# Final sums of a decoder layer split by token tiles: five on VectorE with x in PSUM, three on ScalarE and GpSimd

## The chip, the cores and the metric

The kernel runs on one core of one Trainium2 chip. The metric is the device time of one execution in microseconds (us), lower is better; the median of several executions is compared. A core has a matrix engine (TensorE, PE), a vector engine (VectorE, DVE), a scalar engine (ScalarE, ACT), a general engine (GpSimd, POOL) and a sync engine (SyncE, SP) that here only starts transfers. Each engine works through its own queue in order and waits on semaphores that others raise.

## The reference, cut to what matters

The reference is one decoder layer on x of 16 x 64 x 256 values (1024 tokens, 256 channels): self-attention, cross-attention, and a mixture of 16 experts of which each token uses 4, beside a shared expert. Only the end of the last part matters here:

```
h = jax.nn.silu(jnp.einsum('td,edh->teh', xf, w1)) * jnp.einsum('td,edh->teh', xf, w3)
y = jnp.einsum('teh,ehd,te->td', h, w2, cw)
z = jax.nn.silu(xf @ sw1) * (xf @ sw3) @ sw2
return (y + z).reshape(b, s, d)
...
x = x + _L0_ffn_ref(...)
```

cw holds four weights per token, one for each of its experts, and zeros elsewhere. So the last step for a token is x + z plus four weighted rows of 256 values.

## The kernel before

Tokens lie on the 128 partitions, in NT = 8 tiles of 128 tokens; `X` ("x" in the rows below) is an SBUF tensor of 128 x 8 x 256 fp32 that holds the residual, and at the end x + z. `qkv_phase` computes and rotates queries, keys and values; `attention_phase` holds all the rest, with one hand-written program per engine.

In its last part the kernel does not compute every expert for every token. It sorts the 4096 pairs (token, expert) into NB = 47 blocks of 128 rows of one expert each. For every block POOL gathers the rows from DRAM (L929), PE transposes and multiplies them, ACT and DVE split the operands into a high and a low part (L1110, L1120, L1472, L1479), ACT copies the result of 128 x 256 out of PSUM (`rows_ready`, L1126), and POOL scatters it to the DRAM tensor `expert_rows` (`rows_out`, L935). Row number r * 1024 + token of that tensor is the result for the token's expert of rank r, r from 0 to 3.

The final sums follow. SP loads `expert_rows` rank by rank (L868), 1024 KB per rank, into the SBUF tensor `ranked_rows` (`YL`), as soon as the scatters that the rank needs have landed: rank 0 waits for all blocks but the last three, rank 3 for all. DVE then makes four passes over the 8 tiles (L1505): `x = ranked_rows * g_weight + x`, one scalar_tensor_tensor of 128 x 256 per rank and tile, 32 in all, where `g_weight` (`wk`) has one weight per token and rank. The tile's sum of the rank before must be finished first, which is a wait on `s_fin`. SP stores the result in four transfers of two tiles (L872), 256 KB each, when rank 3 has been added to both of its tiles, and waits for their landing before the program ends.

PE, ACT and POOL have nothing after their last block. The PSUM banks named `ps_outT`, `ps_y` (transposed rows) and `ps_x_queries` (transposed gated values) are last read by DVE at L1479 and L1472.

Of the kernel before, what the change touches and what calls it, by code (L numbers as in the profile page):

```python
# [17 lines left out]
ALU = mybir.AluOpType  # L18
# [4 lines left out]
B, SEQ, D = 16, 64, 256  # L23
T = B * SEQ
NT = T // P
# [22 lines left out]
TOPK, TOPG = 4, 2  # L48
# [7 lines left out]
NB = (TOPK * T + E * (P - 1)) // P  # L56
# [5 lines left out]
def slot(e):  # L62
    return (E - 1 - e) * SLOT
# [7 lines left out]
def bc(ap, axis, n):  # L71

    a = ap.unsqueeze(axis)
    shape = list(a.shape)
    shape[axis] = n
    return a.broadcast_to(shape)
# [104 lines left out]
class Chain:  # L181
# [5 lines left out]
    def then(self, ins):  # L187
        ins.then_inc(self.sem, 1)
        self.n += 1
        self.eng.wait_ge(self.sem, self.n)  # L190
# [37 lines left out]
def expert_high(nc, act, com, e):  # L228

    act.wait_ge(com.s_raw[e % 8], 16 * (e // 8 + 1))  # L230
    nc.scalar.copy(com.W[:, slot(e):slot(e) + W_E], com.raw[e][:]).then_inc(com.s_whi, 1)
# [304 lines left out]
def attention_phase(nc, com, X, QR, KR, V, ident, staged, kept, s_first, s_qk, s_vb, s_wo, mask, ident_b, d, tab, rows,  # L536
# [11 lines left out]
    with ExitStack() as ctx:  # L548
        k = Kit(nc, ctx)
# [57 lines left out]
        wk = late("g_weight", [P, NT, TOPK])  # L607
# [42 lines left out]
        YL = com.ranked[:].rearrange("p (k t d) -> p k t d", k=TOPK, t=NT)  # L650
# [8 lines left out]
        ps_v = [ps_xs, ps_xo]  # L659
        ps_a, ps_b, ps_h, ps_x = [ps_s[0], ps_xs], [ps_s[1], ps_xo], [ps_p, ps_xq], [ps_o, ps_y]  # L660
        ps_z, ps_m = ps_x
        logits = ps_m[:, 0:NT * E]
        counts = ps_m[:, NT * E:(2 * NT + 1) * E].rearrange("p (t e) -> p t e", e=E)
        inverse = ps_m[:, (2 * NT + 1) * E:(2 * NT + 1) * E + NBC]
# [79 lines left out]
        b_xlo = k.sem("b_rows_T_lo")  # L744
# [5 lines left out]
        f_hlo = k.sem("f_gated_T_lo")  # L750
        f_down = k.sem("f_down")
        b_y = k.sem("b_rows_ready")
        b_out = [k.sem(f"b_rows_out{i}") for i in range(3)]
        s_yl = [k.sem(f"e_ranked{r}") for r in range(TOPK)]
        s_fin = k.sem("e_combined")
        s_out = k.sem("e_out")
        block = ctx.enter_context(nc.Block())

# [39 lines left out]
        @block.sync  # L798
        def _(sp):
            stage_q(sp, QR, Q[0], 0, s_qk[0], range(1, 2))  # L800
            stage_v(sp, V, VB[0], 0, s_vb[0])
            stage_q(sp, QR, Q[1], 1, s_qk[1])
            sp.wait_ge(s_vzero, 1)
            stage_v(sp, V, VB[1], 1, s_vb[1])
            sp.wait_ge(s_vsb, NT - N_VE)
            sp.dma_start(WX[:], d["wx"]).then_inc(x_w, 16)
            ctx_d = d["ctx"].rearrange("(t p) c -> p t c", p=P)

            def context(t, r, n):

                if not isinstance(n, int) or n:
                    sp.wait_ge(x_kv, n)
                sp.dma_start(C[:, r, :], ctx_d[:, bass.ds(t, 1), :].rearrange("p o d -> p (o d)")
                             ).then_inc(x_c[r], 16)

            def two_tiles(i):
                for r in range(2):
                    sp.wait_ge(s_scores, 8 * i + 4 * r - 4)
                    stage_q(sp, QR, Q[r], 2 * i + r, s_qk[r])
                    stage_k(sp, KR, KB[r], 2 * i + r, s_qk[r])  # L820
                    context(2 * i + r - 2, r, 0 if isinstance(i, int) else 2 * i + r - 3)
                    sp.wait_ge(s_pv, 8 * i + 4 * r - 4)
                    stage_v(sp, V, VB[r], 2 * i + r, s_vb[r])

            two_tiles(1)
            with sp.Fori(2, NT // 2) as i:
                two_tiles(i)
            for t in (NT - 2, NT - 1):
                context(t, t % 2, t - 1)
            sp.dma_start(gate, d["gate"]).then_inc(f_gate, 16)  # L830
            sp.dma_start(consts[:], d["consts"]).then_inc(s_const, 16)
            sp.dma_start(bias[:], d["bias"].partition_broadcast(P)).then_inc(s_const, 16)

            def expert(e):
                sp.dma_start(com.raw[e][:], d["experts"][e]).then_inc(com.s_raw[e % 8], 16)

            sp.wait_ge(s_y, NUN)
            sp.dma_start(com.shared_raw[0][:], d["shared"][:, 0:UP_S]).then_inc(com.s_sh[0], 16)
            sp.dma_start(com.shared_raw[1][:], d["shared"][:, UP_S:UP_S + DN_S]).then_inc(com.s_sh[1], 16)
            for e in range(EARLY):  # L840
                expert(e)

            def send(g):
                tiles = com.groups[g]
                sp.wait_ge(f_xn, tiles.stop)
                sp.dma_start(tab[tiles.start * P:tiles.stop * P, :].rearrange("(t p) d -> p t d", p=P), xns[g]
                             ).then_inc(com.s_tab, 16)

            send(0)
            send(1)  # L850
            sp.wait_ge(x_norm, NT)
            sp.wait_ge(f_glo, 1)
            for e in range(EARLY, 8):
                expert(e)
            send(2)
            sp.wait_ge(com.s_tab, 48)
            for j in range(3):
                sp.wait_ge(b_in[j], 16)
            for e in range(8, 12):
                expert(e)  # L860
            sp.wait_ge(f_down, NT)
            for e in range(12, E):
                expert(e)
            for r in range(TOPK):
                landed = NB - (TOPK - 1) + r
                for j in range(3):
                    sp.wait_ge(b_out[j], 16 * len(range(j, landed, 3)))
                sp.dma_start(YL[:, r, :, :], rows[r * T:(r + 1) * T, :].rearrange("(t p) d -> p t d", p=P)  # L868
                             ).then_inc(s_yl[r], 16)
            for q in range(4):  # L870
                sp.wait_ge(s_fin, (TOPK - 1) * NT + 2 * (q + 1))
                sp.dma_start(out_d[:, 2 * q:2 * q + 2, :], X[:, 2 * q:2 * q + 2, :]).then_inc(s_out, 16)  # L872
            sp.wait_ge(s_out, 64)

        @block.gpsimd
        def _(pool):
# [49 lines left out]
            def rows_in(b):  # L926
                if b >= ring:
                    pool.wait_ge(b_xT, b - ring + 1)
                nc.gpsimd.indirect_dma_start(  # L929
                    out=row_slots[b % ring], out_offset=None, in_=tab,  # L930
                    in_offset=bass.IndirectOffsetOnAxis(ap=src_i[:, 1, b:b + 1], axis=0)).then_inc(b_in[b % ring], 16)
# [13 lines left out]
            for b in range(NB):  # L945
                rows_out(b)
                if b + ring < NB:
                    rows_in(b + ring)

        @block.scalar  # L950
        def _(act):
# [178 lines left out]
            for i in range(NB + 2):  # L1130
                if i < NB:
                    silu(i)
                if 1 <= i <= NB:
                    h_high(i - 1)
                if i >= 2:
                    rows_ready(i - 2)
                if i + 2 < NB:
                    x_high(i + 2)
                if 8 + i < E:
                    expert_high(nc, act, com, 8 + i)  # L1140

        @block.vector
        def _(dve):
# [153 lines left out]
            def weight_low(e):  # L1297
                expert_low(nc.vector, dve, com, e, com.s_wlo)
# [92 lines left out]
            for t in range(NT):  # L1391
                last = nc.vector.max(top[:, t, :], msk[:, t, :])
            then(last)
            then(nc.vector.memset(top[:, :, TOPK:8], MASKED))
            for t in range(NT):
                last = nc.vector.match_replace(left[:, t, :], top[:, t, :], msk[:, t, :], -MASKED)
# [36 lines left out]
            for c in range(NT // 2):  # L1433
                part = slice(2 * c * TOPK, 2 * (c + 1) * TOPK)
# [50 lines left out]
            for i in range(NB + 1):  # L1485
                if i < NB:
                    gated(i)
                if i >= 1:
                    h_low(i - 1)
                if i + 2 < NB:  # L1490
                    x_low(i + 2)
                if DVE_FIRST + i < E:
                    weight_low(DVE_FIRST + i)
                if i == E:
                    then(nc.vector.tensor_tensor(by_rank, oh[:], bc(sc[:], 2, TOPK), ALU.mult))
                    then(nc.vector.tensor_reduce(wk[:], by_rank, AX.X, ALU.add))
                    then(nc.vector.tensor_reduce(wsum[:, 0, :], wk[:], AX.X, ALU.add))
                    then(nc.vector.reciprocal(wsum[:, 1, :], wsum[:, 0, :]))
                    then(nc.vector.tensor_tensor(wk[:], wk[:], bc(wsum[:, 1, :], 2, TOPK), ALU.mult))
            for r in range(TOPK):  # L1500
                for t in range(NT):
                    dve.wait_ge(s_yl[r], 16)
                    if r:
                        dve.wait_ge(s_fin, (r - 1) * NT + t + 1)
                    nc.vector.scalar_tensor_tensor(X[:, t, :], YL[:, r, t, :], wk[:, t, r:r + 1], X[:, t, :],  # L1505
                                                   ALU.mult, ALU.add).then_inc(s_fin, 1)

        @block.tensor
        def _(pe):
# [466 lines left out]
```

## Time and profile before

| | |
|---|---|
| runs | 466.94, 468.86, 470.52 us, median 468.86 |
| profiled execution | 469.47 us, of which 467.7 us is the span from first to last instruction |
| busy share of the span | PE 85%, DVE 73%, POOL 46%, ACT 42% |
| granted TensorE clock | 0.948 of full speed as a mean |
| last scatter issued by POOL | 446.54 us |
| final sums on DVE | 449.55 us to about 465.1 us |
| stores issued by SP | 462.73 us to about 465.5 us |

The profile gives for each engine the time in which it worked, for each group of equal instructions the count and the mean, and for each idle stretch what ended it. All times within the execution count from the start of the span. Everything the change touches lies in the last 25 us.

### The profile page before, as it was taken

Reading aid. Unit: us, or ns where it says so; the run is one execution under the profiler, and the core shown is the slowest. Engines: PE = TensorE matmul, PEld = TensorE weight load, DVE = VectorE, ACT = ScalarE, POOL = GpSimd, SP = SyncE. Lnnn points to the kernel's source line nnn. Section 1 sums busy time; section 2 is a strip of 40 time slices with the busy share of each in tenths; the row PEclk is TensorE's granted clock in tenths of the full one; section 3 lists DMA queues with packets and bytes.
Section 4 is the critical chain, followed back from the end, with each engine's and each line's share of the span. In section 5 each row is a group of like instructions: output and inputs, shape, how many; then the busy total and the mean of one; then the engine's idle time right before and its main releaser. Section 6 shows DMA issues by size and latency. Waiting matters only on the chain.

```text
span 467.7 us, 8382 instructions
## 1 busy us (share of the span) xinstructions
PE 395.3 (85%) x2515; PEld 347.1 (74%) x2515; DVE 343.7 (73%) x733; ACT 194.4 (42%) x468; POOL 215.0 (46%) x204
## 2 busy tenths in 40 slices
PE   1999997989999999999985697897988799988900
PEld 1788885789989898898873476786866788987800
DVE  6999998677788878898777789787965543443437
ACT  2211132343555464564554343345933354544500
POOL 4399995124323133231322100062888777777620
PEclk9999998999999999999998759899999899999975
DMA  5443204745525244110134260039222233223277
GB/s 146 135 144 81 69 28 91 164 119 128 119 60 116 60 107 102 47 33 0 43 111 197 72 233 1 0 114 406 67 79 89 94 100 99 75 66 84 57 219 230
DMA packets 39715, 48.92 MB, mean 105 GB/s; under 512 B 22172, under 2 KB 30751, under 8 KB 39424
## 3 DMA queue, kind: packets, MB, share of 16 engines
q1 hardware_dynamic: 35168, 38.10, 28.3%
q0 software_dynamic: 4512, 10.37, 7.7%
q8 instruction: 19, 0.31, 0.3%
q14 instruction: 16, 0.13, 0.1%
HBM read 29.57 MB, written 8.26 MB: 81 GB/s over the span
## 4 chain that ended last, share of the span: by engine, by line
PE 44%; DVE 20%; issue 6%; POOL 6%; DMA 4%; ACT 2%; DVEq 0%; ACTq 0%; POOLq 0%
PE ps_scores L1527 5%; PE ps_outT L1549 4%; DMA expert_rows<-rows_out,row_target 3%; PE ps_scores L124 2%; PE ps_y L124 2%; PE ps_y L125 2%; PE ps_y L126 2%; PE ps_x_scores L124 2%; POOL expert_rows L935 2%; PE ps_scores L126 2%; PE ps_scores L125 2%; PE ps_probsT L1537 2%; DVE x L1505 2%; PE ps_x_scores L126 2%; PE ps_x_scores L125 2%
## 5 line engine op out<-in xcount | busy, mean ns | idle before, releaser
L880 POOL TENSOR_TENSOR probabilities<-probabilities,row_inv 128x512 f32<-128x512 f32 x32 | 33.5, 1046 | 105.2 <-DVE row_inv L1191 105.2
L935 POOL DMA_INDIRECT expert_rows<-rows_out,row_target x47 | 50.5, 1074 | 24.1 <-issue 13.7
L954 ACT ACTIVATE probabilities<-probabilities 128x512 f32<-128x512 f32 x32 | 20.2, 632 | 60.2 <-DVE probabilities L1183 60.2
L124 PE MATMUL ps_y<-wo_hi,out_T_hi 128*128 128x256 f32 x128 | 40.2, 314 | 0.0
L929 POOL DMA_INDIRECT rows_in<-token_rows,row_source x17 | 19.1, 1123 | 45.0 <-DVE row_source L1443 40.1
L125 PE MATMUL ps_y<-wo_lo,out_T_hi 128*128 128x256 f32 x128 | 36.0, 282 | 0.0
L126 PE MATMUL ps_y<-wo_hi,out_T_lo 128*128 128x256 f32 x128 | 36.0, 281 | 0.0
L1527 PEld LDWEIGHTS ps_scores<-k_blocks,q_tile 128*128 128x128 f32 x256 | 34.2, 194 | 1.6
L1549 PE MATMUL ps_outT<-probs_T,v_blocks 128*128 128x256 f32 x128 | 33.8, 386 | 1.3 <-DVE out_T_lo L1160 1.3
L1527 PE MATMUL ps_scores<-k_blocks,q_tile 128*128 128x128 f32 x256 | 33.9, 276 | 0.0
L1160 DVE TENSOR_TENSOR out_T_lo<-ps_outT,out_T_hi 128x512 fp32r<-128x512 f32 x32 | 22.0, 688 | 15.5 <-ACT out_T_hi L967 15.4
L1179 DVE TENSOR_REDUCE row_max<-ps_scores 128x8 f32<-128x512 f32 x32 | 22.0, 687 | 12.4 <-PE ps_scores L1527 12.2
L1479 DVE TENSOR_TENSOR rows_T_lo<-ps_outT,rows_T_hi 128x256 fp32r<-128x256 f32 x24 | 10.2, 424 | 25.3 <-ACT rows_T_hi L1110 25.1
L1479 DVE TENSOR_TENSOR rows_T_lo<-ps_y,rows_T_hi 128x256 fp32r<-128x256 f32 x23 | 9.7, 423 | 24.0 <-ACT rows_T_hi L1110 24.0
L124 PEld LDWEIGHTS ps_y<-wo_hi,out_T_hi 128*128 128x128 f32 x128 | 24.3, 190 | 2.7 <-issue 2.3
L1549 PEld LDWEIGHTS ps_outT<-probs_T,v_blocks 128*128 128x128 f32 x128 | 21.8, 190 | 4.3 <-issue 2.2
L125 PEld LDWEIGHTS ps_y<-wo_lo,out_T_hi 128*128 128x128 f32 x128 | 24.3, 190 | 0.4
L126 PEld LDWEIGHTS ps_y<-wo_hi,out_T_lo 128*128 128x128 f32 x128 | 24.3, 190 | 0.0
L474 DVE TENSOR_TENSOR q_tile<-ps_transposed,cos_sin 128x1024 f32<-128x1024 f32 x20 | 23.6, 1215 | 0.5 <-PE ps_transposed L126 0.4
L124 PE MATMUL ps_scores<-experts,rows_T_hi 128*128 (+1 forms) x48 | 17.8, 371 | 6.9 <-DVE rows_T_lo L1479 3.6
L1183 DVE TENSOR_TENSOR probabilities<-ps_scores,row_max 128x512 f32<-128x512 f32 x32 | 22.1, 692 | 1.1
L238 DVE TENSOR_TENSOR experts<-expert_raw,experts 128x1216 fp32r<-128x1216 f32 x16 | 22.6, 1415 | 0.0
(327 smaller groups left out, 1314.8 us busy)
## 6 DMA issues: line engine op xcount, KB each, us to landing
expert_raw<-in_experts SPq DMA_DIRECT2D x16, 608.0 KB, 6.9
q_tile<-q_rotated SPq DMA_DIRECT2D x64, 128.0 KB, 2.4
ranked_rows<-expert_rows SPq DMA_DIRECT2D x4, 1024.0 KB, 7.0
w_raw<-in_wqk SPq DMA_DIRECT2D x10, 256.0 KB, 2.8
wo_raw<-in_wo SPq DMA_DIRECT2D x2, 1024.0 KB, 5.1
k_blocks<-k_rotated SPq DMA_DIRECT2D x64, 32.0 KB, 1.9
v_blocks<-v SPq DMA_DIRECT2D x32, 64.0 KB, 2.2
x<-in_x SPq DMA_DIRECT2D x4, 256.0 KB, 3.7
```

Of the source, the lines that this page charges most:

```text
L124: pe.matmul(out, w[0][w_sl], x[0][x_sl], start=first, stop=False)
L125: pe.matmul(out, w[0][w_sl], x[1][x_sl], start=False, stop=False)
L126: return pe.matmul(out, w[1][w_sl], x[0][x_sl], start=False, stop=last)
L238: ops.tensor_tensor(com.W[:, lo], com.raw[e][:], as_f32(com.W[:, hi]), ALU.subtract).then_inc(sem, 1)
L474: last = nc.vector.tensor_tensor(pr[a].rearrange("p m (b s) -> p m b s", s=SEQ), bc(ps[:, a, :].rearrange("p (b s) -> p b s", s=SEQ), 1, 2 ...
L880: nc.gpsimd.tensor_tensor(e, e, bc(ri[:, q % 4, :], 2, SEQ), ALU.mult).then_inc(s_norm, 1)
L935: nc.gpsimd.indirect_dma_start(out=rows, out_offset=bass.IndirectOffsetOnAxis(ap=dst_i[:, b:b + 1], axis=0), in_=yb[:, b % 3, :], in_offse ...
L1160: nc.vector.tensor_tensor(lo, ps_o[:].rearrange("p (c s) -> p c s", s=SEQ), as_f32(hi), ALU.subtract).then_inc(s_olo, 1)
L1179: nc.vector.tensor_reduce(mx[:, r % 2, :], part, AX.X, ALU.max).then_inc(s_max, 1)
L1183: nc.vector.tensor_tensor(EX[:, r % 4, :, :].rearrange("p x (g s) -> p (x g) s", g=2), part, bc(mx[:, r % 2, :], 2, SEQ), ALU.subtract).th ...
L1527: last = nc.tensor.matmul(ps_s[r % 2][:, x * P:(x + 1) * P], Q[ring][:, gh, m0:m0 + P], KB[ring][:, gh, s, b, :], start=False, stop=x == 3)
L1549: last = nc.tensor.matmul(ps_o[:, x * 2 * P:(x + 1) * 2 * P], VB[ring][:, b, 2 * x + gh, :], PT[:, q % 2, x, :], start=True, stop=True)
```

## The change

The 8 token tiles are divided. For tiles 0 to 4 (`mine` = 5), ACT first copies x from SBUF into PSUM (`sum_at`, 256 columns each in `ps_outT`, `ps_y` and `ps_x_queries`); DVE adds ranks 0 to 2 there, in place, and writes rank 3's sum to `X` in SBUF. For tiles 5 to 7, ACT multiplies the loaded rows by their weight in place (SBUF to SBUF), and POOL adds them to `X` (SBUF, both inputs). DVE has 20 instructions instead of 32; ACT gets 5 copies and 12 multiplications, POOL 12 additions. Three semaphores are new: `s_in` (copies done), `s_scaled` (rows multiplied), `s_finp` (POOL's sums). The four stores are of 2, 2, 1 and 3 tiles instead of four times 2; the last waits for POOL.

```diff
+        sum_at = [ps_x[t // 2][:, (t % 2) * D:(t % 2 + 1) * D] for t in range(4)] + [ps_h[1][:, 0:D]]
+        mine = len(sum_at)
...
-            for q in range(4):
-                sp.wait_ge(s_fin, (TOPK - 1) * NT + 2 * (q + 1))
-                sp.dma_start(out_d[:, 2 * q:2 * q + 2, :], X[:, 2 * q:2 * q + 2, :]).then_inc(s_out, 16)
+            for part in (slice(0, 2), slice(2, 4), slice(4, mine)):
+                sp.wait_ge(s_fin, (TOPK - 1) * mine + part.stop)
+                sp.dma_start(out_d[:, part, :], X[:, part, :]).then_inc(s_out, 16)
+            sp.wait_ge(s_finp, TOPK * (NT - mine))
+            sp.dma_start(out_d[:, mine:NT, :], X[:, mine:NT, :]).then_inc(s_out, 16)
...
+            for r in range(TOPK):
+                for t in range(mine, NT):
+                    pool.wait_ge(s_scaled, r * (NT - mine) + t - mine + 1)
+                    if r:
+                        pool.wait_ge(s_finp, (r - 1) * (NT - mine) + t - mine + 1)
+                    nc.gpsimd.tensor_tensor(X[:, t, :], YL[:, r, t, :], X[:, t, :], ALU.add).then_inc(s_finp, 1)
...
+            act.wait_ge(b_xlo, NB)
+            act.wait_ge(f_hlo, NT + NB)
+            for t in range(mine):
+                last = nc.scalar.copy(sum_at[t], X[:, t, :])
+            last.then_inc(s_in, 1)
+            for r in range(TOPK):
+                act.wait_ge(s_yl[r], 16)
+                for t in range(mine, NT):
+                    nc.scalar.mul(YL[:, r, t, :], YL[:, r, t, :], wk[:, t, r:r + 1]).then_inc(s_scaled, 1)
...
+            dve.wait_ge(s_in, 1)
             for r in range(TOPK):
-                for t in range(NT):
+                for t in range(mine):
                     dve.wait_ge(s_yl[r], 16)
                     if r:
-                        dve.wait_ge(s_fin, (r - 1) * NT + t + 1)
-                    nc.vector.scalar_tensor_tensor(X[:, t, :], YL[:, r, t, :], wk[:, t, r:r + 1], X[:, t, :],
-                                                   ALU.mult, ALU.add).then_inc(s_fin, 1)
+                        dve.wait_ge(s_fin, (r - 1) * mine + t + 1)
+                    nc.vector.scalar_tensor_tensor(X[:, t, :] if r == TOPK - 1 else sum_at[t], YL[:, r, t, :],
+                                                   wk[:, t, r:r + 1], sum_at[t], ALU.mult, ALU.add).then_inc(s_fin, 1)
```

The end of DVE's queue in the kernel before; L1466 and L1472 belong to the last blocks, L1505 is the final sums:

```order
L1466 TENSOR_TENSOR gated<-ps_x_scores,silu 128x176
L1472 TENSOR_TENSOR gated_T_lo<-ps_probsT,gated_T_hi 128x256
L1466 TENSOR_TENSOR gated<-ps_scores,silu 128x176
L1472 TENSOR_TENSOR gated_T_lo<-ps_x_queries,gated_T_hi 128x256
L1472 TENSOR_TENSOR gated_T_lo<-ps_probsT,gated_T_hi 128x256
L1505 SCALAR_TENSOR_TENSOR x<-ranked_rows,g_weight,x 128x256 x32
L548 UNCONDITIONAL_BRANCH
```

The end of DVE's queue in the changed kernel, rank 2 and rank 3 (ranks 0 and 1 read like rank 2):

```order
L1528 SCALAR_TENSOR_TENSOR ps_outT<-ranked_rows,g_weight,ps_outT 128x256 x2
L1528 SCALAR_TENSOR_TENSOR ps_y<-ranked_rows,g_weight,ps_y 128x256 x2
L1528 SCALAR_TENSOR_TENSOR ps_x_queries<-ranked_rows,g_weight,ps_x_queries 128x256
L1528 SCALAR_TENSOR_TENSOR x<-ranked_rows,g_weight,ps_outT 128x256 x2
L1528 SCALAR_TENSOR_TENSOR x<-ranked_rows,g_weight,ps_y 128x256 x2
L1528 SCALAR_TENSOR_TENSOR x<-ranked_rows,g_weight,ps_x_queries 128x256
L548 UNCONDITIONAL_BRANCH
```

A pass has five instructions instead of eight, and one of a rank's inputs, for ranks 0 to 2 also the output, is in PSUM.

The end of ACT's queue before, from the last silu on (L1126 copies a block's result out of PSUM):

```order
L1115 ACTIVATE silu<-ps_scores 128x176
L1120 CAST gated_T_hi<-ps_x_queries 128x256
L1126 COPY rows_out<-ps_scores 128x256
L1120 CAST gated_T_hi<-ps_probsT 128x256
L1126 COPY rows_out<-ps_x_out 128x256
L1126 COPY rows_out<-ps_scores 128x256
L548 UNCONDITIONAL_BRANCH
```

And in the changed kernel, from its last two L1126 copies (now L1139) on:

```order
L1139 COPY rows_out<-ps_x_out 128x256
L1139 COPY rows_out<-ps_scores 128x256
L1157 COPY ps_outT<-x 128x256 x2
L1157 COPY ps_y<-x 128x256 x2
L1157 COPY ps_x_queries<-x 128x256
L1162 ACTIVATE ranked_rows<-ranked_rows,g_weight 128x256 x12
L548 UNCONDITIONAL_BRANCH
```

Nothing of the old work is moved: the five copies and twelve multiplications are put behind it. POOL's queue grows in the same way, by twelve additions behind its last scatter. No activation table load is added on ACT.

## Rows read from the trace of the kernel before

**Rows 1.** The page: busy time and share of each engine over the span

```profile
PE 395.3 (85%) x2515; PEld 347.1 (74%) x2515; DVE 343.7 (73%) x733; ACT 194.4 (42%) x468; POOL 215.0 (46%) x204
```

**Rows 2.** Timeline of the tail: start us, us, engine, line, what, count [idle before]

```profile
443.94 8.79 SPq L868 DMA_DIRECT2D ranked_rows<-expert_rows  x4
...
445.10 0.37 ACT L1126 COPY rows_out<-ps_scores 128x256 f32<-128x256 f32 x1 [0.63 <-PE ps_scores L126]
...
446.54 0.99 POOL L935 DMA_INDIRECT expert_rows<-rows_out,row_target  x1 [0.30 <-issue]
449.55 3.25 DVE L1505 SCALAR_TENSOR_TENSOR x<-ranked_rows,g_weight,x 128x256 f32<-128x256 f32 x8 [5.61 <-DMA ranked_rows<-expert_rows]
455.49 9.59 DVE L1505 SCALAR_TENSOR_TENSOR x<-ranked_rows,g_weight,x 128x256 f32<-128x256 f32 x24 [2.69 <-DMA ranked_rows<-expert_rows]
462.73 2.75 SPq L872 DMA_DIRECT2D out<-x  x4
```

**Rows 3.** The chain that ended last, from 443 us: start us, us, what

```profile
445.25 4.55 DMA expert_rows<-rows_out,row_target
449.80 5.66 DMA ranked_rows<-expert_rows
...
458.66 0.49 DVE x L1505
...
461.83 0.10 DVE x L1505
```

**Rows 4.** Timeline of SP from 450.3 us and from 451 us: start of the last two rank loads

```profile
450.28 2.44 SPq L868 DMA_DIRECT2D ranked_rows<-expert_rows  x2
...
450.91 1.81 SPq L868 DMA_DIRECT2D ranked_rows<-expert_rows  x1
```

**Rows 5.** DMA view, issues at 450.28 us and at 450.91 us: KB each, us to landing

```profile
ranked_rows<-expert_rows SPq DMA_DIRECT2D x1, 1024.0 KB, 8.2
...
ranked_rows<-expert_rows SPq DMA_DIRECT2D x1, 1024.0 KB, 10.5
```

**Rows 6.** Windows of 1 us; last three columns: granted clock, DMA share, GB/s

```profile
458.00:459.00 1.00, 0.00 (x0) 0.00 (x0) 1.00 (x3) 0.00 (x0) 0.00 (x0) 0.50 1.10 349
460.00:461.00 1.00, 0.00 (x0) 0.00 (x0) 1.00 (x3) 0.00 (x0) 0.00 (x0) 0.50 0.67 210
463.00:464.00 1.00, 0.00 (x0) 0.00 (x0) 1.00 (x4) 0.00 (x0) 0.00 (x0) 0.50 0.35 123
464.00:465.00 1.00, 0.00 (x0) 0.00 (x0) 1.00 (x3) 0.00 (x0) 0.00 (x0) 0.50 0.99 324
466.00:467.00 1.00, 0.00 (x0) 0.00 (x0) 0.00 (x0) 0.00 (x0) 0.00 (x0) 0.50 0.81 278
```

**Rows 7.** Tile x from 400 us: engine, op, count: ns min/median/max, first and last start

```profile
L1505 DVE SCALAR_TENSOR_TENSOR x<-ranked_rows,g_weight,x x32: 476/480/486, 449.5 to 464.6; 128x256 f32<-128x256 f32 x32
L872 SPq DMA_DIRECT2D out<-x x4: 372/375/378, 462.7 to 465.1; - x4
```

**Rows 8.** Timeline of DVE at 114 us: a PSUM and an SBUF input, back to back

```profile
114.19 0.42 DVE L1168 TENSOR_TENSOR k_rotated<-ps_y,x 128x256 f32<-128x256 f32 x1
114.52 0.41 DVE L1169 TENSOR_TENSOR x<-ps_y,x 128x256 f32<-128x256 f32 x1
114.85 0.68 DVE L1179 TENSOR_REDUCE row_max<-ps_scores 128x8 f32<-128x512 f32 x1
```

**Rows 9.** ACT and POOL groups by form: count, busy us, mean ns, idle before

```profile
L423 ACT CAST wo_hi<-wo_raw 128x512 fp32r<-128x512 f32 x8 | 4.9, 618 | 0.0
L880 POOL TENSOR_TENSOR probabilities<-probabilities,row_inv 128x512 f32<-128x512 f32 x32 | 33.5, 1046 | 105.2 <-DVE row_inv L1191 105.2
```

**Rows 10.** Timeline at 41 us to 45 us: POOL additions beside DVE work

```profile
41.51 1.30 POOL L411 TENSOR_TENSOR q_rotated<-q_tile 128x512 f32<-128x512 f32 x1
41.67 1.23 DVE L474 TENSOR_TENSOR v_blocks<-ps_transposed,cos_sin 128x1024 f32<-128x1024 f32 x1 [0.26 <-POOL q_rotated L412]
...
43.94 0.68 DVE L449 TENSOR_TENSOR wv_lo<-w_raw,wv_hi 128x512 fp32r<-128x512 f32 x1
44.11 1.68 POOL L411 TENSOR_TENSOR q_rotated<-v_blocks,rope_products 128x512 f32<-128x512 f32 x1
```

**Rows 11.** DMA view, whole span: KB each, median us to landing

```profile
out<-x SPq DMA_DIRECT2D x4, 256.0 KB, 2.2
...
token_rows<-q_rotated SPq DMA_DIRECT2D x1, 512.0 KB, 2.9
...
token_rows<-q_rotated SPq DMA_DIRECT2D x1, 256.0 KB, 2.4
```

More of the change, by code:

```diff
@@ L754, in attention_phase @@
         s_yl = [k.sem(f"e_ranked{r}") for r in range(TOPK)]
+        s_in = k.sem("e_sums_in_psum")
         s_fin = k.sem("e_combined")
+        s_scaled = k.sem("e_scaled")
+        s_finp = k.sem("e_combined_by_pool")
         s_out = k.sem("e_out")
```

## The prediction, written before the changed kernel ran

> **What bounds the kernel now.** I read the page's table of busy shares first [rows 1], then the timeline of the last 25 us [rows 2], the chain of waits that ended last [rows 3], SP's timeline with the landing times of its loads [rows 4, 5], and windows of one microsecond [rows 6]. Over the whole span PE is the busiest with 85%, which says nothing about this change: PE has finished when the final sums begin. The question is what holds the last 20 us.
>
> The tail reads as follows [rows 2]. POOL issues its last scatter at 446.54 us. DVE makes its pass for rank 0 from 449.55, eight instructions in 3.25 us, then stands idle for 2.69 us until rank 1's load has landed. From 455.49 it works without a gap, 24 instructions in 9.59 us, so 9.59 / 24 = 0.40 us from one to the next (each lasts 0.48 us [rows 7] and overlaps its successor). The first store is issued at 462.73; the four issues take 2.75 us and each 0.38 [rows 2, 7], so the last is at 462.73 + 2.75 - 0.38 = 465.1, and the span ends at 467.7.
>
> A DVE busy without a gap looks like the bound, and a third of its instructions leave it. But the loads run just as long. Rank 2's was issued at 450.28 and took 8.2 us, rank 3's at 450.91 and took 10.5 us [rows 4, 5]: they land at about 458.5 and 461.4. While they run, the windows show 349 GB/s and all transfer engines taken, and the stream thins out only between 460 and 461 [rows 6]. The chain puts DVE's start on rank 2 at 458.66 and on rank 3 at 461.83 [rows 3], 0.2 and 0.4 us after the landings. So in the three last passes DVE keeps pace with the transfers (8 x 0.40 = 3.2 us of work against 3.0 us per load), and is at the end only 0.4 us behind. Nothing in the change lets a load start earlier: ranks 1 to 3 are released by scatters, rank 1 at 449.80 [rows 3]. **Only what comes after 461.4 us can shrink**: 467.7 - 461.4 = 6.3 us, of which DVE's last pass is 3.7 with its lag, the last store with the program's end 2.6.
>
> **The change part by part.** The sums below are against the profiled execution (469.47 us, its span of 467.7 and 1.8 around it), which lies 0.6 us above the median of the runs, 468.86.
>
> *ACT's five copies into PSUM.* They start when ACT's last copy is done, 445.10 + 0.37 = 445.5 [rows 2]. A 128x512 cast from SBUF takes 0.62 us [rows 9]; I cost a 128x256 one at 0.4 us, above half of that. Five take 2.0 us and end at 447.5. Rank 0 lands at 449.5, so the cover is 2.0 us. Cost nothing; without cover 2.0 us, and even then only rank 0's pass is late, which has 2.69 us of idle time behind it.
>
> *Ranks 0 to 2 on DVE.* Five instructions of 0.40 us are 2.0 us against 3.0 us between landings, so DVE is idle when rank 3 lands. Even at 0.58 us each the pass would fit. Gain nothing beyond the lag of 0.4 us, since the loads set the pace.
>
> *Rank 3 on DVE.* The pace is not shown for this instruction with PSUM. Two neighbours bound it: the present one, SBUF twice, 0.40 us, and two tensor_tensors that read PSUM and SBUF, which start at 114.19 and 114.52, with the next at 114.85, so 0.33 us [rows 8]. I take 0.40 for the sum, as the operation is the same, and 0.33 as the lower end. From 461.44: second tile done at 461.44 + 0.40 + 0.48 = 462.3, fourth at 463.1, fifth at 463.5. Before, the first store went out at 462.73; now at 462.35 (462.2 at the lower end).
>
> *Rank 3 on ACT and POOL.* ACT starts its first multiplication at 461.44 and ends at 461.85; its next two (about 0.3 us apart, by the part of a cast that is not fixed) run ahead of POOL. POOL's addition of 128x256 is not in the trace. Half of L880's mean is 0.52 us [rows 9], a lower bound since something is fixed in each. Half of the slowest 128x512 addition, 1.68 us [rows 10], is 0.84 us, the upper bound. I take 0.60, nearer to the ops that run undisturbed (1.04 and 1.30 us for twice the size). Three additions from 461.9 end at 463.7 (463.5 to 464.4). For ranks 1 and 2, 0.45 + 3 x 0.60 = 2.25 us stays under the 3.0 us between loads, so POOL carries no arrears into rank 3; that holds up to 0.85 us.
>
> The Trainium skill, "GPSIMD Engine Reference", section on engine selection, advises VectorE for an elementwise addition, since GpSimd is some two times slower with two inputs. Twice DVE's pace would be 0.80 us per addition, inside the bounds above; the sum would then end 0.6 us later than mine.
>
> *The stores.* With 0.38 us per issue the stores go out at 462.35, 463.1, 463.5 and 463.9 (the last waits for POOL, 463.7, and for SP itself). The last carries 384 KB instead of 256. Stores of 256 KB take 2.2 us; the step from 256 to 512 KB cost 0.5 us on another tensor [rows 11], so I add 0.25: 463.9 + 2.45 = 466.35 against 465.1 + 2.2 = 467.3 before. By latency the gain is about 0.95 us.
>
> But the stores are nearly bound by bandwidth too: from 463.6 the windows show 324 and, at the end, 278 GB/s [rows 6], and 1 MB takes 3.2 us so. If they cannot go faster, the end moves only as the first store does, by 0.4 us. The gain lies **between 0.4 and 1.0 us; I take 0.7**. Profiled execution 469.47 - 0.7 = 468.8; median 468.86 - 0.7 = **468.2 us**.
>
> **Rivals.**
>
> *A. The DVE work removed was all on the path (faster).* DVE is in the chain for nearly all of the last 12 us. Nine instructions fewer in ranks 1 to 3 would give 9 x 0.40 = 3.6 us, twelve 4.8 us: 464.1 to 465.3 us. Against it stand the landings at 458.5 and 461.4. They would have to be misread, or the transfers be held up by DVE; the 349 GB/s under a busy DVE speak against that. Chance 4%.
>
> *B. The sums of POOL are the new end (no change).* The last store is late when POOL takes longer than I think: by my figures the gain is used up when POOL ends at 467.3 - 2.45 = 464.85, at (464.85 - 461.9) / 3 = 0.98 us per addition. With 0.80 to 1.0 us the time is 468.4 to 468.9. Speaks for it: no POOL addition of this size is shown. Chance 17%.
>
> *C. DVE and POOL shut each other out (slower).* The trace shows this once: beside DVE's L449, which reads two SBUF tensors and runs until 44.62, POOL's addition takes 1.68 us, while one beside L474, which reads PSUM and SBUF, takes 1.30 [rows 10]. If DVE's new instruction (PSUM, SBUF rows, and SBUF weights as scalars) also shut POOL out, each rank would cost the sum of both, 5 x 0.40 + 3 x 0.60 = 3.8 us, against 3.0 us per load: from 455.5 three ranks end at 466.9, the last store lands at 469.35 instead of 467.3, 2.1 us slower: 470.9 us. It decides when that sum passes 3.3 us or so. The L474 row, where both instructions beside each other take 1.2 to 1.3 us and neither is stretched, speaks against it. The Trainium skill, "SBUF — State Buffer", section "Who interferes with whom", says a VectorE instruction with two SBUF inputs contends with a GpSimd one that reads SBUF, and one with at most one SBUF input does not; by that rule rival C falls, and both rows of the trace agree. Whether weights per partition count as an input no row here shows. Chance 8%.
>
> *D. Something outside the tail moves by a microsecond or more*, as the three programs' queues differ in length and code. The trace shows no place for it; the first 445 us have the same instructions in the same order. Chance 8%, either sign.
>
> **How the numbers follow.** The forecast (0.3 to 1.2 us faster) has 63%. A gives faster; forecast, B, C and most of D lie within 1% (4.7 us), which is about what a measurement of this kernel can tell from no change. So faster by over 1%: 0.04, within 1%: 0.92, slower by over 1%: 0.04 (the worse part of D, and C if its price is doubled). The runs of before spread by 1.8 us around their middle, more than any term here, so the range is 468.2 - 1.8 = 466.4 to 468.2 + 1.8 = 470.0. It leaves out A and C (12%) and part of D.
>
> **What would show it.** In the profile of the changed kernel: rank 3's load still lands about 11.6 us after rank 1's issue; DVE idle for about 1 us before each of the passes for ranks 2 and 3, ended by the load; POOL's additions at about 0.6 us, and its last done about 2.3 us after the landing; first store 0.9 us after the landing, the last 2.4 us. A first store earlier by 0.4 us with an unmoved end would say that bandwidth takes the rest. POOL additions of 0.8 us or more, or DVE's of over 0.5 us beside them, would speak for B or C. The prediction is wrong if rank 3 lands before 460 us (A), or if DVE is still adding rank 2 when it lands.

## The result and the profile after

The changed kernel is slower: 472.89 us as the median of its runs (470.36 to 477.5), against 466.94 for the kernel before in the same sessions; ratio 1.0109, 95% interval 1.0056 to 1.0161, so 2.6 to 7.5 us more (about 5). The slowest run, 477.5, is more than 1.5% above the fastest and is left out of the ratio. The profiled execution took 476.16 us with a span of 474.3 us, 3.3 us above the median. The prediction was 468.2 us within 466.4 to 470.0, with 4% for slower by over 1%: it missed.

The page of the changed kernel, the row of busy times (as in [rows 1]):

```profile
PE 393.0 (83%) x2500; PEld 345.2 (73%) x2515; DVE 338.3 (71%) x721; ACT 200.4 (42%) x485; POOL 224.5 (47%) x216
```

DVE (VectorE) lost 5 us of work, ACT gained 6 and POOL 9.5. The timeline of the tail, with the same columns as [rows 2]:

```profile
449.02 0.98 POOL L942 DMA_INDIRECT expert_rows<-rows_out,row_target  x1 [0.30 <-issue]
...
460.72 0.88 DVE L1528 SCALAR_TENSOR_TENSOR ps_outT<-ranked_rows,g_weight,ps_outT 128x256 f32<-128x256 f32 x2 [1.15 <-DMA ranked_rows<-expert_rows]
...
463.64 1.31 ACT L1162 ACTIVATE ranked_rows<-ranked_rows,g_weight 128x256 f32<-128x256 f32 x3 [1.61 <-DMA ranked_rows<-expert_rows]
463.64 0.87 DVE L1528 SCALAR_TENSOR_TENSOR x<-ranked_rows,g_weight,ps_outT 128x256 f32<-128x256 f32 x2 [0.86 <-DMA ranked_rows<-expert_rows]
464.22 2.10 POOL L961 TENSOR_TENSOR x<-ranked_rows,x 128x256 f32<-128x256 f32 x3 [0.82 <-ACT ranked_rows L1162]
464.43 0.87 DVE L1528 SCALAR_TENSOR_TENSOR x<-ranked_rows,g_weight,ps_y 128x256 f32<-128x256 f32 x2
464.54 1.70 SPq L877 DMA_DIRECT2D out<-x  x3
465.21 0.47 DVE L1528 SCALAR_TENSOR_TENSOR x<-ranked_rows,g_weight,ps_x_queries 128x256 f32<-128x256 f32 x1
466.35 0.39 SPq L879 DMA_DIRECT2D out<-x  x1
```

Up to here it is what the prediction describes: DVE and ACT start rank 3 at its landing (463.6), the first store follows 0.9 us later, POOL is done at 466.32 and the last store goes out at 466.35. (That all of this lies some 2.2 us later than before comes from ahead of the tail: the last scatter is at 449.02 here and at 446.54 in [rows 2]. It isn't put down to the change, since the changed kernel with one instruction more, experiment 3, has it at 445.22, and a kernel with the old sums, experiment 1, at 444.05.)

The last store is issued at 466.35, but the span ends at 474.3. SP's waits after 440 us (us in total, times, longest) show where it stands, first before, then after:

```profile
SPq L548 <- DMA out<-x: 1.8, 1, 1.8
SPq L548 <- PEq L548: 0.2, 1, 0.2
```

```profile
SPq L548 <- PEq L548: 5.1, 1, 5.1
SPq L548 <- DMA out<-x: 2.3, 1, 2.3
```

SP waits 2.3 us for the last store, as foreseen, and then 5.1 us more at L548, the end of the program, where the engines meet. PE is named, but PE's last work is over 20 us old. The instructions of that line tell who was late (queue, kind, count, ns min/median/max, start). Before:

```profile
L548 ACTq DRAIN  x1: 403/403/403, 445.1 to 445.1; - x1
L548 POOLq DRAIN  x1: 9257/9257/9257, 446.0 to 446.0; - x1
L548 DVEq DRAIN  x1: 2911/2911/2911, 462.2 to 462.2; - x1
L548 SPq DRAIN  x1: 7/7/7, 467.4 to 467.4; - x1
```

After:

```profile
L548 POOLq EVENT_SEMAPHORE  x2: 17/17/17, 474.1 to 474.2; - x2
...
L548 ACTq DRAIN  x1: 1332/1332/1332, 463.6 to 463.6; - x1
L548 DVEq DRAIN  x1: 1670/1670/1670, 464.1 to 464.1; - x1
L548 POOLq DRAIN  x1: 9106/9106/9106, 465.0 to 465.0; - x1
L548 SPq DRAIN  x1: 7/7/7, 469.2 to 469.2; - x1
```

Every engine ends with a drain, which for ACT and DVE ends with their last instruction. POOL's does not. Before, it ran from 446.0 to 446.0 + 9.26 = 455.3 us, that is 7.8 us beyond the last scatter (447.53), under the sums and seen by nobody. After, POOL's last instruction ends at 466.32, the drain at 465.0 + 9.1 = 474.1: 7.8 us again, and nothing lies beside it but 2.8 us of stores. The end lies 474.1 - 469.1 = 5.0 us behind the landing of the last store. Counted from the landing of rank 3, which takes out the 2.2 us from ahead of the tail, the span ends 474.3 - 463.6 = 10.7 us later here and 6.3 us later before: 4.4 us of loss, inside the interval above.

The trace of before had a second instance to compare, the end of the first phase (L316), ahead of any transfer issued by POOL:

```profile
L316 POOLq DRAIN  x1: 3754/3754/3754, 72.8 to 72.8; - x1
```

There the drain ends at 76.55 us, 0.03 us after POOL's last addition, which began at 74.81 and took 1.71. So the 7.8 us do not come with every drain of POOL where the engines meet. This led to the theory that the drain is long because POOL issued transfers of its own (94 in this kernel), and to these rivals: that the sums themselves (PSUM accumulation, ScalarE's part, GpSimd against VectorE) cost the time.

### The profile page after: what moved, and what is told of

Same layout as the page of the kernel before. It is cut to its first block, busy times and chain, and to the rows that moved or that the text cites. A ratio compares the mean times of both kernels' runs of the same rounds, so it can differ in the third digit from the quotient of the medians.

```text
span 474.3 us, 8386 instructions
## 1 busy us (share of the span) xinstructions
PE 393.0 (83%) x2500; PEld 345.2 (73%) x2515; DVE 338.3 (71%) x721; ACT 200.4 (42%) x485; POOL 224.5 (47%) x216
## 4 chain that ended last, share of the span: by engine, by line
PE 44%; DVE 18%; issue 8%; POOL 6%; DMA 4%; ACT 2%; POOLq 0%; ACTq 0%; DVEq 0%; SPq 0%
PE ps_scores L1550 5%; PE ps_outT L1572 4%; PE ps_scores L124 2%; DMA expert_rows<-rows_out,row_target 2%; PE ps_y L124 2%; PE ps_x_scores L124 2%; PE ps_y L125 2%; PE ps_y L126 2%; PE ps_scores L125 2%; PE ps_scores L126 2%; PE ps_probsT L1560 2%; PE ps_x_scores L126 2%; PE ps_x_scores L125 2%; POOL expert_rows L942 1%; DVE probabilities L1205 1%
## 5 line engine op out<-in xcount | busy, mean ns | idle before, releaser
L942 POOL DMA_INDIRECT expert_rows<-rows_out,row_target x47 | 51.7, 1101 | 26.9 <-ACT rows_out L1139 14.1
L124 PE MATMUL ps_x_scores<-experts,rows_T_hi 128*128 x46 | 17.5, 380 | 9.5 <-DVE rows_T_lo L1501 4.8
L1139 ACT COPY rows_out<-ps_x_out 128x256 f32<-128x256 f32 x23 | 8.6, 374 | 34.3 <-DMA expert_rows<-rows_out,row_target 32.8
```

The costliest lines, as they stand in the source:

```text
L124: pe.matmul(out, w[0][w_sl], x[0][x_sl], start=first, stop=False)
L942: nc.gpsimd.indirect_dma_start(out=rows, out_offset=bass.IndirectOffsetOnAxis(ap=dst_i[:, b:b + 1], axis=0), in_=yb[:, b % 3, :], in_offse ...
```

## The experiments

**1 and 2. The kernel before with one tiny instruction on POOL.** One memset behind the last scatter, late as in this diff, or early, with `pool.wait_ge(s_fin, 1)`:

```diff
                 if b + ring < NB:
                     rows_in(b + ring)
+            pool.wait_ge(s_fin, TOPK * NT)
+            nc.gpsimd.memset(ones[:, 0:1], 1.0)
```

> The kernel before with one more instruction: a memset of one column of a constant tile on GpSimd, behind its last scatter, which waits until all 32 sums on VectorE are done (about 465.1 us). Nothing is left out. Theory (the drain at the program's end takes GpSimd 7.8 us from its last instruction on, once it has issued its own transfers): the drain ends near 465.2 + 7.8 = 473.0 us instead of 455.3, and the span is 473.2 us, 5.5 us longer than before (1.2%). Rival (the loss of the changed kernel comes from the sums themselves, GpSimd against VectorE, or from what lies ahead of the tail): a memset of one column costs 0.1 us that lies beside the stores, so no change.

> The same memset on GpSimd in the kernel before, but it waits only for the first of the 32 sums (about 450.0 us). Nothing is left out. Theory of the drain: it ends near 450.1 + 7.8 = 457.9 us, under the stores that end at 467.3: no change against before (within 0.3 us of span in the tail), although the instruction is the same as in the run with the late memset. Rival (an instruction on GpSimd behind its transfers costs by itself, wherever it stands): slower by the same amount as there.

Measured: late, ratio 1.0132 (1.009 to 1.0175), 4 to 8 us slower, from four runs; early, 0.9989 (0.9967 to 1.0011), no change. POOL's last row and its drain, in the late kernel:

```profile
462.28 0.10 POOL L950 MEMSET ones<- 128x1 bf16 x1 [17.25 <-DVE x L1507]
```

```profile
L548 POOLq DRAIN  x1: 7874/7874/7874, 462.3 to 462.3; - x1
```

and in the early one:

```profile
448.10 0.10 POOL L950 MEMSET ones<- 128x1 bf16 x1 [2.47 <-DVE x L1507]
```

```profile
L548 POOLq DRAIN  x1: 7874/7874/7874, 448.1 to 448.1; - x1
```

The same 0.1 us instruction, 7.8 us of drain behind it both times; only its place decides whether they show. SP's last wait, late and then early:

```profile
SPq L548 <- PEq L548: 5.7, 1, 5.7
```

```profile
SPq L548 <- PEq L548: 0.2, 1, 0.2
```

The late kernel waits 5.5 us longer where the engines meet, the size that was expected (its whole tail lies some 2.5 us earlier than in [rows 2], so its span of 470.4 us is below the 473.2 of the expectation). With nothing of the sums changed, a loss of the changed kernel's size is there.

**3. The changed kernel with an early drain.**

```diff
                 if b + ring < NB:
                     rows_in(b + ring)
+            nc.gpsimd.drain()
```

> The changed kernel with an explicit drain on GpSimd between its last scatter and its first addition. Nothing is left out. Theory A (the long drain is a debt of the transfers that GpSimd issued, paid once): the explicit drain takes 7.8 us from the last scatter, until about 455 to 457 us, delays the additions of rank 0, which may push those of rank 3 by up to 1.5 us, and the drain at the end is then short, under 0.5 us: span 3 to 5 us shorter than the changed kernel's. Theory B (every drain of GpSimd behind such transfers takes 7.8 us): the explicit one is paid in the idle time and the one at the end takes 7.8 us again: the changed kernel's time, or up to 1.5 us more.

> The changed kernel with the early drain once more, with more rounds, beside the one with the split load, since its interval against before reached almost to no change (0.9944 to 0.9998). Theory: without the drain at the end the change saves what I had forecast, 0.4 to 1.0 us, 0.1% to 0.2%: ratio 0.997 to 0.999. If the time at the end were not all the drain's, the ratio would be 1 or more.

Measured: 0.9971 (0.9944 to 0.9998) against before, and in the second series 1.0008 (0.9975 to 1.0041). The loss is gone; whether a gain is left the two series don't settle. The second ratio lies, by itself, on the side that the expectation gives to a time at the end which is not all the drain's; its interval reaches to both sides. Its profile speaks against that: POOL's drain ends at 462.0 + 1.4 = 463.4, ahead of the last store's landing at 466.1, and the engines meet at 466.2. POOL in the first profile:

```profile
445.22 0.98 POOL L942 DMA_INDIRECT expert_rows<-rows_out,row_target  x1 [0.30 <-issue]
454.06 6.18 POOL L962 TENSOR_TENSOR x<-ranked_rows,x 128x256 f32<-128x256 f32 x9 [7.85 <-issue]
460.71 2.09 POOL L962 TENSOR_TENSOR x<-ranked_rows,x 128x256 f32<-128x256 f32 x3 [0.48 <-ACT ranked_rows L1163]
```

```profile
L548 POOLq DRAIN  x1: 1394/1394/1394, 461.5 to 461.5; - x1
```

The explicit drain holds POOL for 7.85 us behind the last scatter, in time in which it has little to do. The last addition ends at 462.80 and the final drain at 462.9. It is a debt that is paid once (theory A). Counted from the landing of rank 3, the span ends 465.9 - 460.1 = 5.8 us later, against 10.7 in the changed kernel and 6.3 before. The arrears were smaller than I had feared: nine additions in one go end at 460.24, rank 3's start at 460.71 with ScalarE's first product.

**4. The changed kernel without POOL's part.** VectorE adds what ScalarE has multiplied, and POOL's loop is taken out:

```diff
+                for t in range(mine, NT):
+                    dve.wait_ge(s_scaled, r * (NT - mine) + t - mine + 1)
+                    if r:
+                        dve.wait_ge(s_finp, (r - 1) * (NT - mine) + t - mine + 1)
+                    nc.vector.tensor_tensor(X[:, t, :], YL[:, r, t, :], X[:, t, :], ALU.add).then_inc(s_finp, 1)
```

> The changed kernel without GpSimd's part: ScalarE still multiplies the rows of tiles 5 to 7 and VectorE adds them (tensor_tensor, SBUF), after its five tiles in PSUM. Nothing is left out. Theory of the drain: GpSimd's drain ends at 455 us as before, so the loss of the changed kernel is gone; VectorE has 32 instructions again at 0.33 to 0.40 us, so the time is that of before, within 0.5 us of the tail. Rival (PSUM accumulation or ScalarE's part costs the time): as slow as the changed kernel, 1.1% over before.

Measured: 0.9977 (0.995 to 1.0005), no difference from before that can be told, so PSUM accumulation and ScalarE's twelve multiplications do not cost what the changed kernel lost. It also shows how near VectorE's own work comes to the loads' pace: with 32 instructions again, it still waits 0.34 us for the load of rank 2, while for rank 3, which ScalarE starts on at 458.89, it comes from its work on rank 2 without a gap, some 0.07 us later:

```profile
455.99 0.88 DVE L1522 SCALAR_TENSOR_TENSOR ps_outT<-ranked_rows,g_weight,ps_outT 128x256 f32<-128x256 f32 x2 [0.34 <-DMA ranked_rows<-expert_rows]
...
457.95 1.09 DVE L1528 TENSOR_TENSOR x<-ranked_rows,x 128x256 f32<-128x256 f32 x3
458.96 0.86 DVE L1522 SCALAR_TENSOR_TENSOR x<-ranked_rows,g_weight,ps_outT 128x256 f32<-128x256 f32 x2
```

**5. x left in SBUF (rival C turned round).** The early drain is kept, and VectorE's five tiles read and write SBUF only:

```diff
-                    nc.vector.scalar_tensor_tensor(X[:, t, :] if r == TOPK - 1 else sum_at[t], YL[:, r, t, :],
-                                                   wk[:, t, r:r + 1], sum_at[t], ALU.mult, ALU.add).then_inc(s_fin, 1)
+                    nc.vector.scalar_tensor_tensor(X[:, t, :], YL[:, r, t, :],
+                                                   wk[:, t, r:r + 1], X[:, t, :], ALU.mult, ALU.add).then_inc(s_fin, 1)
```

> The changed kernel with the early drain on GpSimd and with x left in SBUF for VectorE's five tiles, so that each of its instructions has two SBUF inputs, as in the kernel before, beside GpSimd's additions. ScalarE's copies into PSUM stay, unused. Nothing else is left out. If VectorE and GpSimd shut each other out with two SBUF inputs (as the stretched addition beside L449 suggests), an addition on GpSimd grows from 0.73 us to about 1.1 us or VectorE's step from 0.40 us to 0.7 us or more, the work of a rank becomes the sum of both, 5 x 0.40 + 3 x 0.69 = 4.1 us against 3.0 us per load, and the last store goes out 2 to 4 us later than with x in PSUM: the tail from the landing of rank 3 to the end grows by that. If they don't, the times of both stay as with x in PSUM and the time is that of the run with the early drain.

Measured: 1.0073 (1.0049 to 1.0097) against before, 3.4 us slower, where the same kernel with x in PSUM (experiment 3) had 0.9971 and 1.0008.

```profile
448.75 2.07 DVE L1529 SCALAR_TENSOR_TENSOR x<-ranked_rows,g_weight,x 128x256 f32<-128x256 f32 x5 [5.68 <-DMA ranked_rows<-expert_rows]
...
454.50 10.23 POOL L962 TENSOR_TENSOR x<-ranked_rows,x 128x256 f32<-128x256 f32 x12 [7.85 <-issue]
...
454.57 11.63 DVE L1529 SCALAR_TENSOR_TENSOR x<-ranked_rows,g_weight,x 128x256 f32<-128x256 f32 x15 [3.75 <-DMA ranked_rows<-expert_rows]
```

Rank 0's five run alone at 0.40 us a step. POOL steps by 10.23 / 12 = 0.85 us instead of 0.69. Of VectorE's fifteen, twelve run beside POOL and three behind its last addition, at 0.40 us again, so the mean of 11.63 / 15 = 0.78 us is a mixture; beside POOL it too takes some 0.86 us a step. One of each takes some 0.85 us where alone they take 0.40 and 0.69: much longer than either, though less than the sum of both, 1.09. Rank 3 is started at 460.91 by ScalarE and VectorE ends at 466.20, 5.3 us later, against 2.0 us with x in PSUM; the last store is issued at 466.79, 5.9 us after the landing, against 2.7. These 3.2 us are the price, inside the 2 to 4 us expected. The Trainium skill says so in "SBUF — State Buffer", section "Who interferes with whom": two SBUF inputs on VectorE contend with a GpSimd instruction that reads SBUF. Of holding x in PSUM the same rule says that it avoids this, and the trace agrees: with one input in PSUM VectorE's step is 0.39 us beside POOL, with the weights read from SBUF all the same.

**6. The drain alone.** A kernel of its own that only copies x: the layer is left out, GpSimd issues N gathers, waits for their landing and for the store, and does one memset.

```diff
+            for n in range(N):
+                if n >= 4:
+                    pool.wait_ge(s_g[n % 4], 16 * (n // 4))
+                nc.gpsimd.indirect_dma_start(
+                    out=got[:, n % 4, :], out_offset=None, in_=d["x"],
+                    in_offset=bass.IndirectOffsetOnAxis(ap=ids[:, 0:1], axis=0)).then_inc(s_g[n % 4], 16)
...
+            pool.wait_ge(s_o, 16)
+            nc.gpsimd.memset(one[:], 1.0)
```

> A kernel of its own, for the drain alone: it copies x to the output by SyncE and leaves out the whole layer. GpSimd issues no transfer, waits for the store and does one memset. Theory (the long drain belongs to transfers issued by GpSimd): the drain at the end lasts under 0.5 us after the memset. Rival (it belongs to the end of the program): 7.8 us.

> The same small kernel, layer left out, with one indirect gather issued by GpSimd at the start, which has landed long before the memset. If the drain has a fixed price once there was such a transfer: 7.8 us after the memset. If it is a price per transfer (94 were issued in the large kernel, 7.8 us): about 0.1 us.

> The same small kernel, layer left out, with 32 indirect gathers by GpSimd. Fixed price: 7.8 us after the memset, as with one gather. Price per transfer: 32 / 94 x 7.8 = 2.7 us.

POOL's drain behind the memset with N = 0, 1 and 32, one execution each:

```profile
L16 POOLq DRAIN  x1: 163/163/163, 11.4 to 11.4; - x1
```

```profile
L16 POOLq DRAIN  x1: 258/258/258, 11.4 to 11.4; - x1
```

```profile
L16 POOLq DRAIN  x1: 2798/2798/2798, 45.0 to 45.0; - x1
```

It is a price per transfer: 95 ns for the first, (2798 - 258) / 31 = 82 ns for each further one. For 94 transfers 163 + 94 x 82 = 7871 ns; the kernel with the late memset showed 7874. (Each of these drains is recorded from about the start of the memset on, so 0.1 us of it is the memset's.) With N = 32 the memset starts as soon as the last gather has landed, but a longer rest does not lower the price: the late memset came after 17.25 us without work on POOL, the early one after 2.47, both with 7874 ns. And with N = 0 the drain at the end of a program is short, so the 7.8 us don't belong to the program's end as such.

**7. A try for more: rank 3's load cut in two.** On top of the early drain, first the rows that ScalarE and GpSimd take:

```diff
-                sp.dma_start(YL[:, r, :, :], rows[r * T:(r + 1) * T, :].rearrange("(t p) d -> p t d", p=P)
-                             ).then_inc(s_yl[r], 16)
+                src = rows[r * T:(r + 1) * T, :].rearrange("(t p) d -> p t d", p=P)
+                if r < TOPK - 1:
+                    sp.dma_start(YL[:, r, :, :], src).then_inc(s_yl[r], 16)
+                else:
+                    sp.dma_start(YL[:, r, mine:NT, :], src[:, mine:NT, :]).then_inc(s_ylp, 16)
+                    sp.dma_start(YL[:, r, 0:mine, :], src[:, 0:mine, :]).then_inc(s_yl[r], 16)
...
-                act.wait_ge(s_yl[r], 16)
+                act.wait_ge(s_yl[r] if r < TOPK - 1 else s_ylp, 16)
```

> The changed kernel with the early drain, and rank 3's load cut in two: first the rows of tiles 5 to 7 (ScalarE and GpSimd), then those of tiles 0 to 4. Nothing is left out. Expected: the first part lands about 1.8 us ahead of the second; GpSimd, which works off its arrears from the drain until shortly before the old landing, starts rank 3 some 0.4 us earlier and is done about 2.2 us after the last landing instead of 2.7, so the last store goes out 0.4 to 0.5 us earlier and the tail is 0.3 to 0.5 us shorter than in the run with the early drain alone; against before 0.3% to 0.4% faster. Rival (the stores are bound by their transfers from the first on): the end does not move against the early drain alone.

Measured: 1.0000 (0.9969 to 1.0031), nothing gained against before. In its profile, one execution, POOL is done as early as expected, 2.25 us after VectorE's start on rank 3 instead of 2.67, but the last store does not go out earlier with it. POOL and SP with the split load:

```profile
458.52 8.24 POOL L967 TENSOR_TENSOR x<-ranked_rows,x 128x256 f32<-128x256 f32 x12 [7.86 <-issue]
465.41 1.70 SPq L882 DMA_DIRECT2D out<-x  x3
467.16 0.45 SPq L884 DMA_DIRECT2D out<-x  x1
```

SP with the early drain alone:

```profile
461.03 1.71 SPq L877 DMA_DIRECT2D out<-x  x3
462.83 0.40 SPq L879 DMA_DIRECT2D out<-x  x1
```

POOL ends at 466.76, but SP is busy with the issue of the third store, that of VectorE's fifth tile, until 465.41 + 1.70 = 467.11, and issues the last at 467.16: 2.65 us after VectorE's start on rank 3 (464.51), against 2.70 with the early drain alone (462.83 - 460.13). That is the reason in this profile, and neither the expectation nor its rival named it: the last store waits for SP's issues as soon as POOL is faster, and its transfer takes 2.7 us in both kernels.

No version beats the kernel before by an amount that these runs can show.

## Why the prediction was wrong, step by step

- **What bounds the tail: right.** Rank 3's load did, with VectorE 0.4 us behind. After the change VectorE idles 1.15 and 0.86 us ahead of ranks 2 and 3, ended by the loads, as forecast ("about 1 us"), and rank 3 lands 11.5 us after rank 1's load is issued (452.10 to 463.64), as forecast (11.6).
- **ACT's five copies: right.** They end at 449.4, 2.3 us ahead of rank 0's landing. One costs 0.37 to 0.38 us, at steps of 0.30, where I took 0.4.
- **VectorE's instruction with PSUM: right at 0.40 us**, the upper of the two neighbours, with 0.48 us each.
- **POOL's addition: mis-sized.** I took 0.60 us; it is 0.73, in steps of 0.69, inside my bounds (0.52 to 0.84). POOL is done 2.7 us after the landing, not 2.3: 0.3 us by its three additions, 0.1 us by ScalarE's first product, which takes 0.49 us where I took 0.41. The last store leaves at +2.7 instead of +2.45. The rule of the Trainium skill quoted with it ("GPSIMD Engine Reference", section on engine selection: GpSimd some two times slower than VectorE with two inputs) would have given 0.80 us, because I doubled the pace of VectorE's weighted sum, of which 0.69 is 1.7 times (0.69 / 0.395). The plain addition on VectorE, three in 1.09 us in experiment 4 with 0.42 us each, steps by 0.34 us, and against that the trace agrees: 0.69 / 0.34 = 2.0 times. (Rival B gives additions of 0.80 us as 468.4 us and the sentence on that rule makes the time 0.6 us longer than 468.2; the first counts from the gain by latency, 0.95 us, the second from the 0.7 us taken.)
- **The stores, 0.4 to 1.0 us gained: the lower end.** From the landing of rank 3 to that of the last store, where the drain has no part: before 467.3 - 461.4 = 5.9 us, with the early drain 465.5 - 460.1 = 5.4 us, in the changed kernel 469.1 - 463.6 = 5.5 us. Of the 0.95 us by latency POOL's later end takes 0.25, and the last store of 384 KB another 0.25, as it takes 2.7 us to land and not 2.45:

```profile
out<-x SPq DMA_DIRECT2D x1, 384.0 KB, 2.7
```

- **The step that failed** is in the first part: "of which DVE's last pass is 3.7 with its lag, the last store with the program's end 2.6". I took the program's end as a fixed piece behind the last store. It is a meeting of all engines, and each comes to it with its own drain. For POOL that drain is 7.8 us and had been hidden for 12 us: it ended at 455.3, with the meeting at 467.3. The text ahead of the prediction says that POOL has nothing after its last block; it has this drain. For ScalarE's copies I named the cover; for the move of POOL's last instruction from 447.5 to the last microseconds I did not, and priced only the additions. With the drain the sum would have read 463.7 + 7.8 = 471.5 us against 467.3, 4.2 us slower, where the profile shows 4.4.
- **Rival B** had the right engine at the wrong place: POOL is the new end, by what follows its sums, not by them. **Rival C** did not occur; experiment 5 shows that it would have without PSUM. Its evidence was stronger than "the trace shows this once": all eight L411 additions of `q_rotated` from `v_blocks` and `rope_products` take 1.67 to 1.74 us, each of them beside VectorE's L449 or L256, which read two SBUF tensors; L412's take 1.30 in the median, and where L412 too runs beside VectorE's work on two SBUF tensors (74.81 us, L256) it takes 1.71. **Rival D**, a microsecond from outside the tail, was not it either: the cause lay inside the tail, in the drain's row at the line of the program's end, which I had not read.

## What to carry to other kernels

Before giving work to an engine that has finished early, look at what that engine still does at the program's end, and count it from its new last instruction. GpSimd that has issued indirect transfers owes some 82 ns for each at its next drain; if it is to work late, drain it explicitly while it is idle (experiment 3), or leave the late work to another engine (experiment 4). Either takes the loss away here; neither is shown to gain. Where VectorE and GpSimd are to work side by side, holding one of VectorE's operands in PSUM kept them from slowing each other (experiments 3 and 5).

## What the runs showed of the hardware that I had not expected

- GpSimd's drain takes some 0.08 us more for each indirect transfer that it issued since its last drain, though all have landed: 0.16 us with none, 0.26 with one, 2.80 with 32, 7.87 with 94. A drain in between settles it, and the next is short (0.1 us behind the last addition).
- A wait at the program's end is put down to PE by the profile (5.1 us) though POOL was the late one; only the rows of the drains tell.
- VectorE and GpSimd, both with two SBUF inputs, take some 0.85 us for one instruction of each, where alone VectorE takes 0.40 and GpSimd 0.69; with VectorE's x in PSUM neither slows the other (0.39 and 0.69 side by side).
